# Gate and up products of a chunk as seven half-size products instead of eight, with A_down turned inside down

### Which function is being tuned?

```python
# x: (64 items, 32 tokens, 512), float32; first layer (cond weight, shared and grouped LoRA) leaves x
def lora_add(base, inp, A, B):                 # one adapter of 16 for each item, rank 16
    Ab, Bb = A[layer_idx][lora_indices], B[layer_idx][lora_indices]
    t = jnp.einsum('bri,bni->bnr', Ab, inp)
    return base + jnp.einsum('bor,bnr->bno', Bb, t) * 0.5
gate = lora_add(jnp.einsum('bnh,fh->bnf', x, W_gate), x, A_gate, B_gate)   # f = 1376
up = lora_add(jnp.einsum('bnh,fh->bnf', x, W_up), x, A_up, B_up)
act = jax.nn.silu(gate) * up
down = lora_add(jnp.einsum('bnf,hf->bnh', act, W_down), act, A_down, B_down)
# x + (down @ W.T + b + the LoRA of the rank that the router picks for the token)
```

### Which lines change?

The weights of a chunk form two by two quarters (gate or up, first or second half of the inputs), and a block's inputs two by two (half of the inputs, half of the tokens). Instead of the eight quarter products the change computes seven (`unit`), on sums of quarters: weight sums on VectorE (`add_weights`), activation sums on VectorE (`sum_t`), each split into hi and lo. Four results are copied out of PSUM by ScalarE while their bank goes on accumulating (`keep`), and VectorE adds the copies at the end (`final`). All products of a chunk have 256 columns. The split of W_down's low part goes from GpSimd to VectorE, the turn of A_down to between the third and fourth tile of the `down` ahead of it, and the splits of the activation sums (`high_t`, `low_t`) to the head of a block.

```diff
+UNITS_W = 7
...
+U_A11, U_S1, U_A12, U_S2, U_S4, U_A22, U_S3 = range(UNITS_W)
+B11, B21, B12, B22, T1, T2, T4, T3 = range(2 * UNITS_X)
+X_OF = (B11, T1, B21, T2, B22, T4, T3)
+SUMS = (U_S1, U_S2, U_S4, U_S3)
...
+        def weight_sum(u):
+            raw = {U_A11: 0, U_A12: 1, U_A22: 3}
+            if u in raw:
+                return gu_raw[:, raw[u] * 2 * P:(raw[u] + 1) * 2 * P]
+            return s_two[:] if u == U_S2 else gu_sum[:, u, :]
...
+            def low_gu(n):
+                for u in range(UNITS_W):
+                    pool.wait_ge(S["gu_hi_s"], UNITS_W * n + u + 1)
+                    if u == U_S1:
+                        pool.wait_ge(S["gu_add"], len(SUMS) * n + 2)
+                    low(gu_lo[:, u, :], weight_sum(u), gu_hi[:, u, :], S["gu_lo_s"])
...
+            rows(0)
+            rows(1)
+            low_gu(0)
+            for n in range(NF * NTB):
+                t, fc = divmod(n, NF)
+                if n + 1 < NF * NTB:
+                    low_gu(n + 1)
+                if n + 2 < NF * NTB:
+                    rows(n + 2)
...
+            def high_gu(u, n, k=None):
+                if k is not None:
+                    act.wait_ge(S["u_ps"], UNITS_W * k + u + 1)
+                if u == U_A11:
+                    act.wait_ge(S["gu_in"], 16 * (n + 1))
+                if u in SUMS:
+                    act.wait_ge(S["gu_add"], len(SUMS) * n + SUMS.index(u) + 1)
+                high(gu_hi[:, u, :], weight_sum(u), S["gu_hi_s"])
+            def high_bu(par, m):
+                act.wait_ge(S[f"ab_in{par}"], 16 * NGT * (m + 1))
                 high(bu[:, par], ab[:, par, :, P:STAB], S["bu_hi_s"])
+            def keep(k, ps, place):
+                act.wait_ge(S["u_ps"], place)
+                act.activation(snap[:, k, :], ps[:, 0:GT], ACT.Copy).then_inc(S["snap_s"], 1)
...
+            def high_t(t):
+                for k, u in enumerate((T1, T2, T4, T3)):
+                    if t and k == 0:
+                        act.wait_ge(S["u_ps"], UNITS_W * NF * t)
+                    act.wait_ge(S["xt_sum"], GI * (4 * t + k + 1))
+                    high(XT[t][:, u], T_SUM[k][:], S["xt_hi_s"])
...
-                def step(fc, j, par):
-                    n = NF * t + fc
+                def step(fc, n, m, par):
                     first = isinstance(fc, int) and fc == 0
-                    if not first and not last(fc):
-                        high_gu(1 - par, n + 1, n)
-                        high_bu(1 - par, (NF // 2 + par) * t + j + par + 1)
+                    more = not (last(fc) and t == NTB - 1)
+                    after = n + 1
                     act.wait_ge(S["ad_ps"], n + 1)
-                    act.wait_ge(S["dn_ps"], n if first else n - 1)
+                    act.wait_ge(S["dn_ps"], max(n - 1, 0) if isinstance(n, int) else n - 1)
                     high(ad[:, par, :].rearrange("p (g k n) -> p g k n", g=NGT, k=2)[:, :, 0, :],
                          psX[:, 0:P].rearrange("p (g n) -> p g n", g=NGT), S["ad_hi_s"])
+                    keep(0, psG, UNITS_W * n + U_A11 + 1)
+                    if more:
+                        high_gu(U_A11, after, n)
+                    keep(1, psU, UNITS_W * n + U_S1 + 1)
+                    if more:
+                        high_gu(U_S1, after, n)
+                        high_gu(U_A12, after, n)
                     act.wait_ge(S["dn_in"], 16 * (n + 1))
                     high(dn_hi[:, par, :], dn_raw[:], S["dn_hi_s"])
+                    keep(2, psG, UNITS_W * n + U_S2 + 1)
+                    if more:
+                        high_gu(U_S2, after, n)
...
+                    act.wait_ge(S["fin_s"], 4 * n + 2)
+                    act.wait_ge(S["act_f_s"], n)
+                    act.activation(silu[:], silu[:], ACT.Silu).then_inc(S["silu_s"], 1)
+                    if more:
+                        high_gu(U_S4, after, n)
+                        high_gu(U_A22, after, n)
+                    keep(3, psG, UNITS_W * n + U_S3 + 1)
+                    if more:
+                        high_gu(U_S3, after, n)
+                        high_bu(1 - par, m + par)
                     columns(act, fc, t, taken, placed)
-                    act.wait_ge(S["gate_ps"], n + 1)
-                    act.wait_ge(S["act_f_s"], n)
-                    act.activation(silu[:], psG[:], ACT.Silu).then_inc(S["silu_s"], 1)
                     act.wait_ge(S["act_f_s"], n + 1)
                     high(act_hi[:, par, :], act_f[:], S["act_hi_s"])
-                    if first:
-                        act.wait_ge(S["fix_in"], 64 * (t + 1))
-                        act.wait_ge(S["h_ps"], C * t)
+                    if last(fc, 3):
+                        act.wait_ge(S["fixb_in"], 32 * (t + 1))
                         high(bd_hi[:], fix_b[:], S["bd_hi_s"])
+                        act.wait_ge(S["bd_hi_s"], 2 * t + 1)
                         high(bd_lo[HALF:P], fix_b[HALF:P], S["bd_hi_s"])
...
+                    high_x1(t + 1, 0, taken[:GI])
+                    high_x1(t + 1, 1, taken[GI:])
                     high_at(t + 1)
                 act.wait_ge(S["td_m"], t + 1)
                 high(td_hi[:], tm[:, 1, :], S["td_hi_s"])
                 high(td_lo[0:HALF], tm[0:HALF, 1, :], S["td_hi_s"])
                 if t < NTB - 1:
-                    high_gu(0, NF * t + NF, NF * t + NF)
-                    high_bu(0, (NF // 2 + 1) * (t + 1) + 1)
                     high_tg(t + 1, 0)
                     high_tg(t + 1, 1)
-                    high_gu(1, NF * t + NF + 1, NF * t + NF)
-                    high_bu(1, NF // 2 * (t + 1) + 1)
+                    high_t(t + 1)
                 put_h(t, placed)
...
+            def add_weights(k, m, n=None):
+                block = [gu_raw[:, q * 2 * P:(q + 1) * 2 * P] for q in range(4)]
+                one, other, op = ((block[2], block[3], ALU.add), (gu_sum[:, U_S1, :], block[0], ALU.subtract),
+                                  (block[1], s_two[:], ALU.subtract), (block[0], block[2], ALU.subtract))[k]
+                if k == 0:
+                    dve.wait_ge(S["gu_in"], 16 * (m + 1))
+                elif k < 3:
+                    dve.wait_ge(S["gu_add"], len(SUMS) * m + k)
+                if n is not None and k == 1:
+                    dve.wait_ge(S["gu_lo_s"], UNITS_W * n + U_S2 + 1)
+                elif n is not None:
+                    dve.wait_ge(S["u_ps"], UNITS_W * n + SUMS[k] + 1)
+                dve.tensor_tensor(weight_sum(SUMS[k]), one, other, op).then_inc(S["gu_add"], 1)
...
+            def sum_t(t, k, at):
+                dve.wait_ge(S["xt_lo_s"], 4 * t)
+                if k:
+                    dve.wait_ge(S["xt_sum"], GI * (4 * t + k))
+                def x(half, part, i):
+                    return x_all[:, 2 * half:2 * half + 2, bass.ds(at[GI * part + i], ITEM_T)]
+                for i in range(GI):
+                    own = slice(i * ITEM_T, (i + 1) * ITEM_T)
+                    one, other = ((x(0, 1, i), x(0, 0, i)), (x(1, 1, i), t_one[:, :, own]),
+                                  (x(1, 0, i), t_two[:, :, own]), (x(1, 1, i), x(0, 1, i)))[k]
+                    dve.tensor_tensor(T_SUM[k][:, :, own], one, other, ALU.subtract).then_inc(S["xt_sum"], 1)
+            def low_t(t, k):
+                u = (T1, T2, T4, T3)[k]
+                dve.wait_ge(S["xt_hi_s"], 4 * t + k + 1)
+                low(xt_lo[:, u], T_SUM[k][:], XT[t][:, u], S["xt_lo_s"])
+            def final(dst, k, bank, n):
+                dve.wait_ge(S["l_ps"], 4 * n + (0, 1, 2, 3)[k] + 1)
+                dve.wait_ge(S["snap_s"], 4 * n + (1, 3, 4, 2)[k])
+                dve.tensor_tensor(dst, bank[:, 0:GT], snap[:, (0, 2, 3, 1)[k], :], ALU.add
+                                  ).then_inc(S["fin_s"], 1)
...
             low_bu(0, 0)
+            dve.wait_ge(S["x1_f"], C * NTB)
+            sum_t(0, 0, taken)
             open_tg(0)
+            low_t(0, 0)
+            for k in range(1, 4):
+                sum_t(0, k, taken)
+                low_t(0, k)
...
-                def step(fc, j, par):
-                    n = NF * t + fc
-                    first = isinstance(fc, int) and fc == 0
+                def step(fc, n, m, par):
+                    more = not (last(fc) and t == NTB - 1)
                     dve.wait_ge(S["ad_hi_s"], n + 1)
                     parts = ad[:, par, :].rearrange("p (g k n) -> p g k n", g=NGT, k=2)
                     low(parts[:, :, 1, :], psX[:, 0:P].rearrange("p (g n) -> p g n", g=NGT), parts[:, :, 0, :],
                         S["ad_lo_s"])
+                    if more:
+                        add_weights(0, n + 1, n)
+                    dve.wait_ge(S["act_f_s"], n)
+                    final(silu[:, 0:GT], 0, psX, n)
+                    if more:
+                        add_weights(1, n + 1, n)
+                    dve.wait_ge(S["dn_hi_s"], n + 1)
+                    low(dn_lo[:, par, :], dn_raw[:], dn_hi[:, par, :], S["dn_lo_s"])
```

(177 more changed lines are left out.)

193 lines of the change are left out of this document (103 added, 90 removed).

### What did one profiled run look like?

The page is one execution under the profiler, slowest core; times in us unless marked ns, Lnnn a source line. Parts: engine busy times, 40 slices in busy tenths (PEclk is TensorE's granted clock), DMA queues, the critical chain, the costliest instruction groups (busy, mean ns, idle before and its releaser), DMA issues.

```text
span 689.8 us, 11103 instructions
## 1 busy us (share of the span) xinstructions
PE 672.2 (97%) x3363; PEld 560.3 (81%) x3363; DVE 313.8 (45%) x741; ACT 295.7 (43%) x636; POOL 352.9 (51%) x266
## 2 busy tenths in 40 slices
PE   4999999998999999999999999999999999999998
PEld 3877888887888888888888888888888888887776
DVE  5588777646322224622212742232472224234665
ACT  3586553236534425634322654333464333344210
POOL 2366300413886674687676388686548777400000
PEclk9999999999999999999999999999999999999999
DMA  8893551301553444344443244443434434200113
GB/s 295 321 412 128 204 215 61 88 28 51 170 154 110 141 165 153 119 146 144 144 144 124 84 146 145 145 129 96 153 103 156 149 105 119 81 1 1 62 61 123
DMA packets 32898, 92.74 MB, mean 134 GB/s; under 512 B 5552, under 2 KB 6128, under 8 KB 31312
## 3 DMA queue, kind: packets, MB, share of 16 engines
q1 hardware_dynamic: 22160, 60.92, 26.5%
q0 software_dynamic: 10320, 30.94, 13.5%
q10 hardware_dynamic: 368, 0.29, 0.2%
HBM read 82.17 MB, written 9.96 MB: 134 GB/s over the span
## 4 chain that ended last, share of the span: by engine, by line
PE 90%; ACT 4%; DVE 3%; issue 2%; ACTq 1%; DMA 0%; DVEq 0%
PE psD L1478 10%; PE psD L1479 10%; PE psD L1480 10%; PE psG L1478 6%; PE psG L1480 6%; PE psG L1479 6%; PE psU L1480 6%; PE psU L1478 6%; PE psU L1479 6%; PE psD L1561 2%; PE psD L1563 2%; PE psD L1562 2%; PE psG L1485 1%; PE psG L1484 1%; PE psT L1485 1%
## 5 line engine op out<-in xcount | busy, mean ns | idle before, releaser
L617 POOL TENSOR_TENSOR gu_lo<-gu_raw,gu_hi 128x1024 fp32r<-128x1024 f32 x44 | 113.1, 2571 | 101.1 <-ACT gu_hi L698 98.3
L1357 DVE TENSOR_TENSOR act_f<-psU,silu 128x512 f32<-128x512 f32 x44 | 30.4, 692 | 187.4 <-ACT silu L889 99.3
L653 POOL DMA_INDIRECT ab<-in_ab,idx_tab x88 | 86.4, 982 | 20.8 <-issue 17.7
L889 ACT ACTIVATE silu<-psG 128x512 f32<-128x512 f32 x44 | 26.2, 596 | 152.5 <-issue 86.7
L1478 PE MATMUL psD<-act_hi,dn_hi 128*128 128x512 f32 x176 | 69.0, 392 | 0.0
L1479 PE MATMUL psD<-act_lo,dn_hi 128*128 128x512 f32 x176 | 69.0, 392 | 0.0
L1480 PE MATMUL psD<-act_hi,dn_lo 128*128 128x512 f32 x176 | 68.6, 390 | 0.0
L617 POOL TENSOR_TENSOR dn_lo<-dn_raw,dn_hi 128x512 fp32r<-128x512 f32 x44 | 57.4, 1304 | 20.8 <-ACT dn_hi L698 20.8
L1478 PE MATMUL psG<-x_hi,gu_hi 128*128 128x512 f32 x132 | 54.2, 411 | 0.6 <-ACT silu L889 0.6
L656 POOL DMA_INDIRECT ad_raw<-in_ab,idx_down x44 | 45.1, 1024 | 13.4 <-issue 13.4
L1480 PE MATMUL psG<-x_hi,gu_lo 128*128 128x512 f32 x132 | 51.7, 392 | 0.0
(11 more groups left out here) (372 smaller groups left out, 1716.2 us busy)
## 6 DMA issues: line engine op xcount, KB each, us to landing
gu_raw<-in_gu SPq DMA_DIRECT2D x44, 512.0 KB
dn_raw<-in_dn SPq DMA_DIRECT2D x44, 256.0 KB
cond_w_raw<-in_cond_w SPq DMA_DIRECT2D x8, 1024.0 KB, 8.1
x_all<-in_x_t SPq DMA_DIRECT2D x4, 1024.0 KB, 6.7
out_t<-x_all SPq DMA_DIRECT2D x15, 256.0 KB, 2.1
tok<-h_scratch SPq DMA_DIRECT2D x3, 1024.0 KB, 5.5
ab<-in_ab,idx_tab POOLq DMA_INDIRECT x88
kraw<-in_kern SPq DMA_DIRECT2D x1, 1024.0 KB
```

What stands on the lines that cost most here:

```text
L617: pool.tensor_tensor(dst, x, hi, ALU.subtract).then_inc(s, 1)
L653: pool.indirect_dma_start(ab[:, par, g, :], None, a["ab"], bass.IndirectOffsetOnAxis(idx_tab[:, NGT * t + g, fc:fc + 1], 0)).then_inc(S[f" ...
L889: act.activation(silu[:], psG[:], ACT.Silu).then_inc(S["silu_s"], 1)
L1357: dve.tensor_tensor(act_f[:], psU[:], silu[:], ALU.mult).then_inc(S["act_f_s"], 1)
```

### How fast was the old version?

| | |
|---|---|
| time of the kernel before, median of 3 runs | 693.86 us |
| span of the profiled execution | 689.8 us |
| TensorE busy | 672.2 us (97%) |
| VectorE, ScalarE, GpSimd busy | 313.8, 295.7, 352.9 us |
| share of the chain that ended last | PE 90%, ACT 4%, DVE 3%, issue 2% |
| granted TensorE clock | 1.000 of full speed |
| VectorE, 128x512 (act_f) and 128x128 (ad) | 692 ns and 291 ns |
| GpSimd, gu_lo 128x1024 | 2571 ns |

### What did the forecast say?

The prediction took TensorE, busy 97% of the span, to bound the stage before, and a chain through VectorE after. Its terms, -12 + 13 + 27 + 6 + 8 = +42 less overlapping waits, led to 728 us, range 702 to 748.

### What happened to the run time?

Slower: a run takes 22.3% more time than it did.

The kernel after takes 848.26 us (median of 4 runs, 845.01 to 852.26) where the kernel before takes 693.83 us in the same comparison: ratio 1.2227, 95% interval 1.2184 to 1.2271. It is slower by 154 us. Of all runs told here one, at 818.74 us in the run with GpSimd's split cut short, was in a slower state and is left out; the other runs of a kernel agree within 1.2%.

What follows compares the result with a forecast made beforehand.

Steps and rivals of the forecast that it cites:

- chunks: Over all chunks of the gate/up/down stage: a round of some 9.5 us against 9.78 us before, some 12 us gained.
- late chunks and the end of a block: Last chunk's activation 1.9 us later, three times; sums of the next block's tokens, some 3 us a block: +6 and +8.
- heads of three blocks: Block heads: four activation-sum splits ahead of the copies of h delay ad and the third product, about 9 us each, +27.
- up to chunk 1 of the first block: First block's head: 13 us lost, since the activation sums themselves are made there too.
- overlap of the waits: Whole kernel: the summed loss of +42 shrinks by what the waits overlap.
- 42 matmuls of 256 columns at 0.12 us: Gate and up of a chunk: 5.45 to 5.04 us, 18 us saved over 44 chunks if TensorE stays the limit.
- the chain: Each round from the third product: other products, ScalarE copy, weight splits, bu, last sum, act_f, act_hi, act_lo, ad; some 9.5 us.
- If the waits hide behind products and splits: Alternative for the whole kernel: it ends faster, near 680 us; chance of faster 0.12.

### Why was the prediction wrong in its size?

The kernel went from 693.83 to 848.26 us. **The main cause: TensorE, which had set the pace alone, was made to wait for the small operations that seven products need around them, on GpSimd, VectorE and ScalarE, each engine in its program order.** It stood idle for 142.9 us instead of 17.6 us. With the same 4155 matmuls, and only such side operations shortened, left out or moved, the time came back step by step:

| kernel | us |
|---|---|
| the change | 848.26 |
| GpSimd's weight splits cut, register loads moved, activation sums left out from the second block on | 783.74 |
| and the third product not waiting for A_down | 766.28 |
| and token positions as constants, B_down gathered and split once | 729.45 |
| and the copies of h behind the activation of chunk 0 | 722.32 |

That is 126 of the 154 us; some 4 us of it stand ahead of the first turn of A_down (172.1 us in the last kernel's trace, 176.5 us in that of the change), as they do in runs whose edits all lie behind it. The 29 us left over the kernel before weren't split by a run. In the trace of the last kernel 13.7 us of them stand before chunk 1 of the first block, where the sums of that block are still made (the turn of A_down at 184.5 us instead of 170.8 us), and about 4 us at each later change of block (29.9 against 25.7 us).

The terms of the forecast against the two traces, in us:

| | forecast | measured |
|---|---|---|
| chunks (measured: from chunk 1 to 8 of each block) | -12 | +44.9 |
| late chunks and the end of a block, up to the next block's ranks | +14 | +58.7 |
| heads of three blocks, from the ranks to chunk 1 | +27 | +25.7 |
| up to chunk 1 of the first block | +13 | +19.5 |
| behind the last chunk's turn | 0 | +7.3 |
| overlap of the waits | -8 | |
| sum | +34 | +156.1 |

Point by point:

- *42 matmuls of 256 columns at 0.12 us replace 24 of 512 columns at 0.227 us and save 0.41 us a chunk.* Right as a price: the pitch was 0.12 us, and with the waits out of the way a chunk takes 9.4 us where a chunk before takes 9.8 us.
- *TensorE does not stay the limit; the third product waits for the split of A_down, and that wait is the chain's.* The wait is there, 55.6 us in all, but it is not what sets the middle chunks: with it alone taken away they stayed at 10.8 to 11.0 us and the kernel took 835.77 us. Taken away on top of the cuts in the second row of the table of kernels it gave 17.5 us, from 783.74 to 766.28 us.
- *The chain takes 9.5 us a round, so some 12 us are gained over all chunks.* This is the first step that failed. The middle chunks took 10.8 us, and the gain turned into a loss of 1 us a chunk. The step costed one chain and put GpSimd's round at nothing: seven splits and three gathers kept GpSimd busy for 9.64 us of a chunk, where it had some 6.9 us before, and the raw weights have one buffer, whose next load (3.4 us) starts only behind the last split. With four of the seven splits cut to 32 columns the middle chunks took 9.75 us, near the chain's 9.5 us, and the kernel 808.79 us, 39.5 us less, the largest piece that one edit alone gave back. The same round made the step from chunk 2 to 3 14.1 us, where GpSimd gathers B_down too; it fell to 9.9 us. Whether the one buffer or GpSimd's own work holds the round was not separated: both fill it.
- *The late chunks lose some 3 us a block for the sums of the next block's tokens, and the last chunk's activation comes 1.9 us later.* This is the second step that failed, and the term with the largest loss. In the second block two late steps alone lost 4.1 and 3.8 us (13.9 and 13.6 against 9.8 us), and up to the first product of the next block's ranks another 9.1 us went (23.3 us from the last turn instead of 14.2 us). The forecast left out the split of B_down, which the change moved into the late chunks, and the loads of token positions into registers: 33.4 us over the kernel in which VectorE ran no instruction ahead of the split of an adapter's B rows (bu). The loads were there before, in slack; the change put them between the products and the last sum. With the loads moved behind the split of A_down, where they still stand in VectorE's order, the kernel took 834.73 us, 13.5 us less, of which some 3 us stand ahead of chunk 1 of the first block. Positions as constants, together with one gather and split of B_down, gave another 36.8 us on top of the other cuts; by the steps of single chunks the loads are about 2 us of each late chunk and B_down 2 us of one.
- *The head of a block loses about 9 us, the first one 13 us.* Right for the later blocks: from the first product of the ranks to chunk 1's turn it took 19.9 us where it had taken 11.4 us, and TensorE waited there 3.13 us for A_down, whose split stood behind four splits of activation sums and the copies of h, as forecast; 2.40 us for those four splits themselves came ahead of it. That the size fits so well is in part luck: behind such waits TensorE also ran at half its clock, some 1.7 us at that head, which the forecast did not have (last section). The first block lost 19.5 us to that point (190.33 against 170.83 us). Some 4 us of that is no cost of the change: with only the later blocks' activation sums left out, an edit that lies behind this point, the turn came at 186.1 us, 15.3 us late.
- *If the waits hide behind products and splits, the kernel ends faster, near 680 us.* They didn't hide. Moving the register loads gave 13.5 us, cutting GpSimd's splits 39.5 us and leaving out the activation sums 14.4 us, each alone, and the three together 64.5 us.

So the direction was right, and the sum of +34 us had less than a quarter of the loss. What failed was the inventory: the chain was costed from the operations in its own data flow, and neither GpSimd's round with the raw weights nor what else stands in VectorE's and ScalarE's order was on the list.

### What carries over to other kernels?

Trading TensorE columns for sums, splits and copies pays only while each of these stays off a loop that closes once per round. Before such a change, list for each round the whole work of every engine, gathers included, every single-buffered tile (load, all its readers, next load) and, for each engine that feeds TensorE, everything that stands in its program order between the last operand it gets and the one that it hands on, register loads included. Slack that hid an operation before must be looked for again: here loads into registers that stood in slack in the old order cost about 2 us in each late chunk of the new one.

### What did the hardware show that was not expected?

**VectorE and GpSimd stopped each other.** A sum of two tiles in SBUF, 128x256, usually 0.42 us on VectorE, took 3.08 us while GpSimd ran four splits back to back. VectorE of the kernel after, and GpSimd at the same time:

```profile
359.44 3.08 DVE L1314 TENSOR_TENSOR gu_sum<-gu_raw,s_two 128x256 f32<-128x256 f32 x1
362.44 0.41 DVE L1314 TENSOR_TENSOR gu_sum<-gu_raw 128x256 f32<-128x256 f32 x1
```

```profile
359.42 0.75 POOL L657 TENSOR_TENSOR gu_lo<-gu_raw,gu_hi 128x256 fp32r<-128x256 f32 x1
...
361.51 0.71 POOL L657 TENSOR_TENSOR gu_lo<-s_two,gu_hi 128x256 fp32r<-128x256 f32 x1
```

The last of the four splits ends at 362.22 us, VectorE's sum 0.3 us later. In a middle chunk it goes the other way as well: GpSimd's split takes 0.73 us alone and up to 1.19 us beside VectorE. A group of VectorE's operations with two inputs in SBUF (the x86 row, from 150 to 760 us), and one that reads a PSUM bank and SBUF (the x44 row, over the kernel), each with the mean ns of one, in the kernel after:

```profile
L1314 DVE TENSOR_TENSOR gu_sum<-gu_raw 128x256 f32<-128x256 f32 x86 | 54.8, 637 | 44.4 <-DMA gu_raw<-in_gu 39.4 <-PE psG L1621 3.8
...
L1417 DVE TENSOR_TENSOR act_f<-psG,snap 128x256 f32<-128x256 f32 x44 | 18.7, 425 | 4.0 <-issue 2.6
```

and in the kernel with GpSimd's splits cut short:

```profile
L1315 DVE TENSOR_TENSOR gu_sum<-gu_raw 128x256 f32<-128x256 f32 x86 | 37.6, 437 | 34.6 <-PE psG L1622 25.7 <-DMA gu_raw<-in_gu 7.8 <-PE psU L1622 0.8
...
L1418 DVE TENSOR_TENSOR act_f<-psG,snap 128x256 f32<-128x256 f32 x44 | 18.7, 425 | 4.0 <-issue 2.6
```

The sum falls from 637 to 437 ns when GpSimd has less to do; the one with an input in PSUM stays at 425 ns. The Trainium skill, page "SBUF — State Buffer", section "Who interferes with whom", states that a VectorE instruction with two SBUF inputs contends with a GpSimd instruction that reads SBUF, that the shared port is an exclusive lock, and that one with at most one SBUF input, outside the 2-port modes, does not contend. The traces agree: 637 against 437 ns for the first, the 3.08 us for the lock, and 425 ns in both kernels for the last. In the middle chunk shown above the seven splits took 6.37 us, where seven at 0.73 us make 5.1 us; so by this estimate some 1.3 us of the round of 10.8 us is this lock. How much of the 39.5 us is the lock and how much GpSimd's smaller work was not separated by a run.

**TensorE's clock fell to half at the head of a block.** The kernel after in stretches of 2 us: busy time of each engine with its instructions, then the granted clock, the DMA share and GB/s.

```profile
476.00:478.00 2.00, 0.12 (x2) 0.00 (x0) 1.97 (x4) 1.49 (x3) 0.00 (x0) 1.00 0.00 0
478.00:480.00 2.00, 1.09 (x7) 0.86 (x7) 2.00 (x4) 2.00 (x12) 0.00 (x0) 1.00 0.01 4
480.00:482.00 2.00, 0.00 (x0) 0.00 (x0) 1.97 (x14) 2.00 (x14) 0.14 (x1) 0.54 0.00 0
482.00:484.00 2.00, 1.26 (x6) 1.26 (x7) 1.02 (x6) 0.47 (x2) 0.59 (x1) 0.50 0.00 0
484.00:486.00 2.00, 2.00 (x11) 2.00 (x11) 1.08 (x3) 0.94 (x2) 0.18 (x1) 0.50 0.00 0
```

TensorE was busy for 0.12, 1.09 and 0.00 us in three stretches, and the grant fell from 1.00 to 0.50, from 2.4 to 1.2 GHz. The next 19 matmuls ran at a pitch of 0.21 us, so a wait of 3.13 us cost about 19 x 0.09 = 1.7 us again behind it. The kernel before kept 1.000 throughout.
